# One Mamba-and-experts layer on one core: loops written out, and POOL's marker additions taken away

## The chip, the core and the metric

The kernel runs on one core of a Trainium2 chip. The metric is the device time of one execution in microseconds, and the median of the runs stands for a kernel. TensorE, VectorE, ScalarE, GpSimd and SyncE are called PE, DVE, ACT, POOL and SP here, as in the profile.

## The reference, cut to what matters

The input x is 2 x 128 x 64 x 256. The 64 positions are independent sequences of 128 steps, in 2 batches. The layer is a Mamba block and then eight experts, with a residual around each:

```
x = x + LN(mamba(LN(x)))                       # scan over T = 128, d_inner 512, d_state 16
    h = h * exp(dt * A[:, s]) + dt * u * B[s]  # for each of the 16 states s
    y = sum_s h[s] * C[s] + u * D ;  y = y * silu(z) ;  out = y @ W_out
t = t + sum_e w_e * (relu(bn(relu(bn(LN(t) @ W1_e)) @ W2_e)) @ Wo_e + bo_e)
```

All of it is float32.

## The kernel before

The 64 sequence positions are cut into 32 groups (`NG`) of two positions, which are 512 columns (`G` = 2 batches x 2 positions x 128 steps). The channels lie on the partitions, and the 512 inner channels are 4 chunks (`DC`). The program is a pipeline of 35 bodies, k = -1 to 33. Body k projects group k+1, scans group k, finishes ("mix") group k-1 and runs the experts of group k-2. A body has 16 steps, one for each state s.

Each engine has a program of its own, and its instructions start in the order written there. Engines wait for each other on semaphores. In a step of the scan these are the parts:

- ACT writes the decays `da` (line 481), two chunks at a time.
- PE spreads row B[s] over the partitions (`b_ps`, line 263).
- DVE multiplies (`dbu_ps`, line 713) and scans (`hbuf`, line 723), chunk by chunk. A scan into a half (two chunks) of `hbuf` first waits on `y_moved` until the half's content of two steps ago has been moved.
- POOL multiplies the half by C[s] in place (the product, `hbuf<-hbuf,c_s`, line 845), and starts a transfer that adds it to `yacc` in SBUF (the accumulating transfer, `yacc<-hbuf`, line 856). Such a transfer of a half waits for the product (`hp_done`) and for the transfer of the same half in the step before (`y_moved`).
- SP loads C[s] for the coming step from HBM, spread over the partitions.

`hbuf` has two buffers, by s % 2. POOL does 32 products and 32 accumulating transfers in a body, and besides two gate products (line 867), three whole-tile operations, the small steps of three layer norms, and two accumulating transfers into `dt` (lines 888 and 893). On DVE two large operations stand beside them, `compensate` (line 734, `yacc<-zs,yacc`) and `discretise` (line 762, `dtu<-dtu,dt`, the last of a body).

Before each accumulating transfer POOL does a marker addition: a 128x1 addition into `half_bn` whose result nobody reads (lines 855, 887 and 892). It carries the waits, and the transfer behind it carries none.

`pipeline` (line 179) writes bodies -1 to 2 and 29 to 33 straight into each engine's program. Bodies 3 to 28 are a loop of 13 turns with two bodies each. Within the loop k is a register, so the values that semaphores are compared with are computed by register instructions, and at each turn the engine branches back. The unrolled bodies 2, 29 and 30 do the same work as the bodies of the loop, but for a few parts that the last ones don't need. All five engines have such a loop.

Of the kernel before, what the change touches and what calls it, by code (L numbers as in the profile page):

```python
# [33 lines left out]
NG = NN // GN  # L34
# [17 lines left out]
def build(nc, x, w_in, w_out, w_x, w_dt, wr, w1, w2, wo, bo, vecs, rows, sel, ident, out):  # L52
    ctx = ExitStack()
    with ctx:
        def sb(name, shape, dt=F32):
            return ctx.enter_context(nc.sbuf_tensor(name, shape, dt))
# [26 lines left out]
        consts = sb("consts", [P, 6, TILES])  # L83
        half_bn = sb("half_bn", [P, NE * KC])
# [81 lines left out]
        def two(half):  # L166

            return slice(2 * half, 2 * half + 2)
# [7 lines left out]
        def l3_bank(half):  # L176
            return f_ps[1 + half]

        def pipeline(eng, body):

            body(-1, 1, project=True)
            body(0, 0, project=True, scan=True)
            body(1, 1, project=True, scan=True, mix=True)
            body(2, 0, project=True, scan=True, mix=True, experts=True)
            with eng.Fori(3, NG - 4, 2) as k:
                body(k, 1, project=True, scan=True, mix=True, experts=True)
                body(k + 1, 0, project=True, scan=True, mix=True, experts=True)
            body(NG - 3, 1, project=True, scan=True, mix=True, experts=True)
            body(NG - 2, 0, project=True, scan=True, mix=True, experts=True)
            body(NG - 1, 1, scan=True, mix=True, experts=True)  # L190
            body(NG, 0, mix=True, experts=True)
            body(NG + 1, 1, experts=True)

        def first(k, n):

# [4 lines left out]
        def _(sp):  # L200
# [48 lines left out]
                        sp.wait_ge(y_done, 2 * NE * (q + 1))  # L249
                        sp.dma_start(x_rows(ov, q), tiled(t_acc[par])).then_inc(stored, 16)  # L250

            pipeline(sp, body)
            sp.wait_ge(stored, 16 * NG)


# [1 line left out]
        def _(pe):  # L257
# [204 lines left out]

            pe.wait_ge(w_loaded, 16 * N_W)
            pe.wait_ge(set_dve, 6)
            pipeline(pe, body)


        @block.scalar
        def _(act):
# [191 lines left out]
            act.wait_ge(set_dve, 2)  # L661
            act.activation(a_neg[:, :, :], a_neg[:, :, :], ACT.Exp).then_inc(set_act, 1)
            act.wait_ge(set_dve, 7)
            pipeline(act, body)


        @block.vector
        def _(dve):
# [147 lines left out]
            dve.wait_ge(set_dve, SET_DVE - 1)  # L816
            lo = slice(HALF, P)
            dve.tensor_tensor(bo_s[lo, :], bo_raw[lo, :], bo_s[lo, :].bitcast(F32), ALU.subtract).then_inc(set_dve, 1)
            pipeline(dve, body)


        @block.gpsimd
        def _(pool):
# [12 lines left out]
            def body(k, par, project=False, scan=False, mix=False, experts=False):  # L836
                p, f = k + 1, k - 1
                ahead = project and not (isinstance(k, int) and k == NG - 2)
                def product(g, s, half):
                    i, h = DS * g + s, hbuf[s % 2][:, two(half), :]  # L840
                    if half == 0:
                        pool.wait_ge(c_loaded[s % 2], 8 * DS * g + 16 * (s // 2 + 1))
                    pool.wait_ge(scan_done, DC * i + 2 * half + 2)
                    c = c_s[s % 2][:, :].unsqueeze(1).to_broadcast([P, 2, G])
                    pool.tensor_tensor(h, h, c, ALU.mult).then_inc(hp_done, 1)  # L845

                def add(g, into, s, half):
                    i = DS * g + s
                    y, h = into[:, two(half), :], hbuf[s % 2][:, two(half), :]
                    pool.wait_ge(hp_done, 2 * i + 1 + half)  # L850
                    if s == 0 and half == 0:
                        pool.wait_ge(skip_ready, g + 1)
                    if s > 0:
                        pool.wait_ge(y_moved[half], 16 * i)
                    pool.tensor_tensor(half_bn[:, half:half + 1], consts[:, 0, 0:1], consts[:, 0, 0:1], ALU.add)  # L855
                    pool.dma_start(y, h, accum_op=ALU.add).then_inc(y_moved[half], 16)  # L856

                for s in range(DS):
                    half = s % 2
                    if mix and s == 0:  # L860
                        product(f, DS - 1, 1)
                        add(f, yacc[1 - par], DS - 1, 1)
                    if mix and s in (0, 1):
                        y, z = yacc[1 - par][:, two(half), :], zs[:, two(half), :]
                        pool.wait_ge(y_moved[half], 16 * DS * (f + 1))
                        pool.wait_ge(zs_ready, DC * f + 2 * half + 2)
                        pool.tensor_tensor(y, y, z, ALU.mult).then_inc(gated, 1)  # L867
                    if scan and s > 0:
                        product(k, s - 1, 1)
                        add(k, yacc[par], s - 1, 1)  # L870
                    gamma, beta = (row[:, c:c + DM].unsqueeze(1).to_broadcast([P, TILES, DM])
                                   for c in (R_GAMMA, R_BETA))
                    if mix and s == 4:
                        pool.wait_ge(res_loaded, 16 * (f + 1))
                        pool.tensor_tensor(t_acc[1 - par][:, :, :], t_acc[1 - par][:, :, :], beta,  # L875
                                           ALU.add).then_inc(affine, 1)
                    if mix and s == 7:
                        pool.wait_ge(ln_out[LN_O], f + 1)
                        pool.tensor_tensor(o_n[:, :, :], o_n[:, :, :], gamma, ALU.mult).then_inc(affine, 1)  # L879
                    if mix and s == 8:  # L880
                        pool.wait_ge(affine, 2 * f + 2)
                        pool.tensor_tensor(t_acc[1 - par][:, :, :], t_acc[1 - par][:, :, :], o_n[:, :, :],  # L882
                                           ALU.add).then_inc(t_ready, 1)
                    r = dt[1 - par][:, :, :]
                    if project and s == 10:
                        pool.wait_ge(comp_ready, p + 1)
                        pool.tensor_tensor(half_bn[:, 2:3], consts[:, 0, 0:1], consts[:, 0, 0:1], ALU.add)
                        pool.dma_start(r, yacc[1 - par][:, :, :], accum_op=ALU.add).then_inc(comp_added, 16)
                    if project and s == 12:
                        pool.wait_ge(ln_ready, p + 1)  # L890
                        pool.wait_ge(comp_added, 16 * (p + 1))
                        pool.tensor_tensor(half_bn[:, 3:4], consts[:, 0, 0:1], consts[:, 0, 0:1], ALU.add)
                        pool.dma_start(r, zs[:, :, :], accum_op=ALU.add).then_inc(dt_ready, 16)
                    if mix and s == 6:
                        scale_and_bias(LN_O, f)
                    if ahead and s == 14:
                        scale_and_bias(LN_C, k + 2)
                    if scan:
                        product(k, s, 0)
                        add(k, yacc[par], s, 0)  # L900
                    if mix and s == 9:
                        scale_and_bias(LN_T, f)
# [10 lines left out]
            for layer in range(2):  # L913
# [4 lines left out]
                for step in range(6):  # L918
# [6 lines left out]
                           lambda: pool.tensor_tensor(bias, bias, be, ALU.add))[step]()  # L925
                    ins.then_inc(set_pool, 1)
                    done += 1
            pipeline(pool, body)


# [46 lines left out]
```

## Time and profile before

| | us |
|---|---|
| median of 3 runs | 5041.76 (5032.06 to 5042.22) |
| profiled execution, its device time | 5043.51 |
| its span, first to last instruction | 5041.7 |

| engine | busy us | share of the span |
|---|---|---|
| DVE | 4466.8 | 89% |
| POOL | 4242.4 | 84% |
| PE | 4183.1 | 83% |
| ACT | 3559.9 | 71% |

Busy time counts the record of each instruction. Register, branch and semaphore instructions are not in it. "Idle before" is the time in which an engine had nothing in work ahead of an instruction, and the name behind `<-` is what ended it. "issue" there means that nothing else in the profile explains the idle time. The chain of waits is followed back from the last instruction to what released it, step by step.

### The profile page before, as it was taken

Reading aid. Unit: us, or ns where it says so; the run is one execution under the profiler, and the core shown is the slowest. Engines: PE = TensorE matmul, PEld = TensorE weight load, DVE = VectorE, ACT = ScalarE, POOL = GpSimd, SP = SyncE. Lnnn points to the kernel's source line nnn. Section 1 sums busy time; section 2 is a strip of 40 time slices with the busy share of each in tenths; the row PEclk is TensorE's granted clock in tenths of the full one; section 3 lists DMA queues with packets and bytes.
Section 4 is the critical chain, followed back from the end, with each engine's and each line's share of the span. In section 5 each row is a group of like instructions: output and inputs, shape, how many; then the busy total and the mean of one; then the engine's idle time right before and its main releaser. Section 6 shows DMA issues by size and latency. Waiting matters only on the chain.

```text
span 5041.7 us, 55553 instructions
## 1 busy us (share of the span) xinstructions
PE 4183.1 (83%) x13184; PEld 2425.9 (48%) x13184; DVE 4466.8 (89%) x5290; ACT 3559.9 (71%) x6434; POOL 4242.4 (84%) x3769
## 2 busy tenths in 40 slices
PE   3358888888888888888888888888888888888899
PEld 1125455454555454545455545455544454545455
DVE  4989999989999999899989999899998999999961
ACT  4667777777776777676777777777676777777653
POOL 3898888988988888898988988888888988898960
PEclk7679999999999999999999999999999999999999
DMA  4877778777777877777878778778777878777850
GB/s 137 178 164 170 153 165 174 170 157 167 161 158 171 172 157 170 157 164 168 174 156 171 164 153 173 168 158 172 154 162 164 175 155 170 163 162 166 174 116 9
DMA packets 262675, 802.97 MB, mean 159 GB/s; under 512 B 31264, under 2 KB 31536, under 8 KB 253552
## 3 DMA queue, kind: packets, MB, share of 16 engines
q0 software_dynamic: 156672, 604.05, 60.8%
q1 hardware_dynamic: 105584, 194.39, 13.2%
q8 instruction: 134, 2.20, 0.2%
q14 instruction: 285, 2.33, 0.1%
HBM read 176.52 MB, written 17.83 MB: 39 GB/s over the span
## 4 chain that ended last, share of the span: by engine, by line
POOL 56%; issue 20%; DMA 12%; PE 6%; DVE 3%; ACT 2%; POOLq 1%; SPq 0%; DVEq 0%; ACTq 0%
POOL hbuf L845 36%; DMA yacc<-hbuf 11%; POOL yacc L856 7%; POOL half_bn L855 4%; PE f_ps L268 3%; POOL yacc L867 2%; POOL ln_scale L830 1%; DVE hbuf L723 1%; POOL o_n L879 1%; POOL t_acc L882 1%; PE f_ps L302 1%; PE r_ps L321 1%; POOL t_acc L875 1%; DVE dtu L699 1%; DVE dbu_ps L713 1%
## 5 line engine op out<-in xcount | busy, mean ns | idle before, releaser
L845 POOL TENSOR_TENSOR hbuf<-hbuf,c_s 128x1024 f32<-128x1024 f32 x1024 | 2711.1, 2648 | 54.5 <-DVE hbuf L723 35.1
L723 DVE TENSOR_TENSOR_SCAN hbuf<-da,dbu_ps 128x512 f32<-128x512 f32 x2048 | 2377.8, 1201 | 246.0 <-DMA yacc<-hbuf 223.5
L268 PE MATMUL f_ps<-t_t,w_s 128*128 128x512 f32 x2048 | 1115.7, 681 | 315.1 <-DVE t_acc L681 274.1
L481 ACT ACTIVATE da<-dt,vec 128x508 f32<-128x508 f32 x2048 | 1346.8, 708 | 39.7 <-DVE hbuf L723 23.4
L713 DVE TENSOR_TENSOR dbu_ps<-dtu,b_ps 128x512 f32<-128x512 f32 x2048 | 1315.8, 681 | 45.3 <-issue 35.9
L521 ACT ACTIVATE h<-f_ps,bn 128x512 f32<-128x512 f32 x1024 | 783.6, 769 | 711.1 <-PE f_ps L268 709.1
L302 PE MATMUL f_ps<-wo_s,h 128*128 128x256 f32 x4096 | 1041.7, 383 | 0.9 <-ACT h L521 0.9
L856 POOL DMA_DIRECT2D yacc<-hbuf x1024 | 917.4, 896 | 92.2 <-issue 91.3
L268 PE MATMUL f_ps<-h,w_s 128*128 128x512 f32 x2048 | 953.2, 604 | 23.1 <-DVE t_acc L681 22.4
L302 PEld LDWEIGHTS f_ps<-wo_s,h 128*128 128x128 f32 x4096 | 746.6, 193 | 199.4 <-issue 117.7
L268 PEld LDWEIGHTS f_ps<-t_t,w_s 128*128 128x128 f32 x2048 | 419.8, 212 | 835.7 <-issue 414.0
L321 PE MATMUL r_ps<-x_t,w_in_s 128*128 128x512 f32 x1024 | 535.9, 649 | 113.1 <-DVE dtu L699 88.8
L268 PEld LDWEIGHTS f_ps<-h,w_s 128*128 128x128 f32 x2048 | 380.8, 194 | 429.1 <-issue 363.5
L855 POOL TENSOR_TENSOR half_bn<-consts 128x1 f32<-128x1 f32 x1024 | 303.0, 296 | 297.9 <-DMA yacc<-hbuf 195.4
L681 DVE SCALAR_TENSOR_TENSOR t_acc<-f_ps,wgt,t_acc 128x512 f32<-128x512 f32 x512 | 373.4, 729 | 179.8 <-PE f_ps L303 179.7
L303 PE MATMUL f_ps<-bo_s,sel_r 128*128 128x256 f32 x1024 | 482.8, 471 | 0.0
L321 PEld LDWEIGHTS r_ps<-x_t,w_in_s 128*128 128x128 f32 x1024 | 199.5, 207 | 383.3 <-issue 197.4
L552 ACT ACTIVATE dtu<-r_ps,vec 128x512 f32<-128x512 f32 x128 | 88.0, 687 | 410.8 <-PE r_ps L321 410.8
L263 PE MATMUL b_ps<-rows_r,sel_r 128*128 128x512 f32 x512 | 313.4, 612 | 45.5 <-DVE dbu_ps L713 45.5
L699 DVE SCALAR_TENSOR_TENSOR dtu<-r_ps,vec,dtu 128x508 f32<-128x508 f32 (+2 forms) x384 | 279.4, 728 | 26.3 <-ACT dtu L552 25.8
L310 PE MATMUL r_ps<-w_out_s,yacc 128*128 128x256 f32 x1024 | 246.4, 396 | 15.2 <-DVE dtu L699 14.3
L310 PEld LDWEIGHTS r_ps<-w_out_s,yacc 128*128 128x128 f32 x1024 | 201.3, 199 | 73.7 <-DVE dtu L699 33.4
(90 smaller groups left out, 3613.9 us busy)
## 6 DMA issues: line engine op xcount, KB each, us to landing
yacc<-hbuf POOLq DMA_DIRECT2D x1024, 512.0 KB, 5.7
c_s<-c_hbm SPq DMA_DIRECT2D x512, 256.0 KB, 3.6
dt<-yacc POOLq DMA_DIRECT2D x32, 1024.0 KB, 10.0
dt<-zs POOLq DMA_DIRECT2D x32, 1024.0 KB, 10.1
x_in<-in_x SPq DMA_DIRECT2D x32, 512.0 KB, 5.6
t_acc<-in_x SPq DMA_DIRECT2D x32, 512.0 KB, 7.7
out_y<-t_acc SPq DMA_DIRECT2D x32, 512.0 KB, 5.8
w_s<-in_w SPq DMA_DIRECT2D x2, 2048.0 KB, 10.0
```

The source lines that it names most:

```text
L268: mm = pe.matmul(bank[:, :], w[:, e, c, half * P:(half + 1) * P], act[:, c, :], start=(c == 0), stop=(c == KC - 1))
L302: pe.matmul(out, h2[:, c, tile * P:(tile + 1) * P], wo_s[:, e, c, :], start=(c == 0), stop=False)
L303: mm = pe.matmul(out, sel_r[:, e:e + 1].to_broadcast([P, P]), bo_s[:, :], start=False, stop=True)
L310: mm = pe.matmul(r_ps[:, j * DM:(j + 1) * DM], yacc_f[:, c, tile * P:(tile + 1) * P], w_out_s[:, c, :], start=(c == 0), stop=(c == DC - 1))
L321: mm = pe.matmul(bank, w_in_s[:, c, col:col + P], xt[:, c, :], start=(c == 0), stop=(c == KC - 1))
L481: ins = act.activation(by_time(da[s % 2][:, d, :], 1), by_time(dt[par][:, d, :], 1), ACT.Exp, scale=a_neg[:, d, s:s + 1])
L521: act.activation(h[:, half, :], bank(half)[:, :], ACT.Relu, scale=bn[:, layer, 0, e, half:half + 1], bias=bn[:, layer, 1, e, half:half + 1 ...
L713: dve.tensor_tensor(dbu_ps[:, c % 2, :], dtu[par][:, c, :], b_ps[s % 2][:, :], ALU.mult).then_inc(dbu_done, 1)
L723: dve.tensor_tensor_scan(hbuf[s % 2][:, c, :], da[s % 2][:, c, :], dbu_ps[:, c % 2, :], 0.0, ALU.mult, ALU.add).then_inc(scan_done, 1)
L845: pool.tensor_tensor(h, h, c, ALU.mult).then_inc(hp_done, 1)
L855: pool.tensor_tensor(half_bn[:, half:half + 1], consts[:, 0, 0:1], consts[:, 0, 0:1], ALU.add)
L856: pool.dma_start(y, h, accum_op=ALU.add).then_inc(y_moved[half], 16)
```

## The change

`pipeline` is replaced by `unrolled`, which calls `body` for k = -1 to 33 with k always a plain number, on all five engines. The same bodies are run with the same flags; there are no loop turns, and each semaphore value is a constant. The three marker additions are gone, and the waits that stood ahead of them now stand ahead of the transfers.

```diff
-        def pipeline(eng, body):
-
-            body(-1, 1, project=True)
-            body(0, 0, project=True, scan=True)
-            body(1, 1, project=True, scan=True, mix=True)
-            body(2, 0, project=True, scan=True, mix=True, experts=True)
-            with eng.Fori(3, NG - 4, 2) as k:
-                body(k, 1, project=True, scan=True, mix=True, experts=True)
-                body(k + 1, 0, project=True, scan=True, mix=True, experts=True)
-            body(NG - 3, 1, project=True, scan=True, mix=True, experts=True)
-            body(NG - 2, 0, project=True, scan=True, mix=True, experts=True)
-            body(NG - 1, 1, scan=True, mix=True, experts=True)
-            body(NG, 0, mix=True, experts=True)
-            body(NG + 1, 1, experts=True)
+        def unrolled(body):
+            for k in range(-1, NG + 2):
+                body(k, k % 2, project=k <= NG - 2, scan=0 <= k < NG, mix=1 <= k <= NG, experts=k >= 2)
...
-            pipeline(pe, body)
+            unrolled(body)
...
                     if s > 0:
                         pool.wait_ge(y_moved[half], 16 * i)
-                    pool.tensor_tensor(half_bn[:, half:half + 1], consts[:, 0, 0:1], consts[:, 0, 0:1], ALU.add)
                     pool.dma_start(y, h, accum_op=ALU.add).then_inc(y_moved[half], 16)
...
                         pool.wait_ge(comp_ready, p + 1)
-                        pool.tensor_tensor(half_bn[:, 2:3], consts[:, 0, 0:1], consts[:, 0, 0:1], ALU.add)
                         pool.dma_start(r, yacc[1 - par][:, :, :], accum_op=ALU.add).then_inc(comp_added, 16)
...
                         pool.wait_ge(comp_added, 16 * (p + 1))
-                        pool.tensor_tensor(half_bn[:, 3:4], consts[:, 0, 0:1], consts[:, 0, 0:1], ALU.add)
                         pool.dma_start(r, zs[:, :, :], accum_op=ALU.add).then_inc(dt_ready, 16)
```

On POOL, in the loop, two products with their markers and transfers stand as follows in the order of the program. ISA and REGISTER_ALU are the register instructions, and the names in brackets are the semaphores that were waited for by then.

```order
L843 ISA [waits c_loaded1]
L845 TENSOR_TENSOR hbuf<-hbuf,c_s 128x1024 [waits scan_done]
L850 ISA
L854 REGISTER_ALU [waits hp_done]
L855 TENSOR_TENSOR half_bn<-consts 128x1 [waits y_moved0]
L856 DMA yacc<-hbuf 128x1024
L843 REGISTER_ALU
L845 TENSOR_TENSOR hbuf<-hbuf,c_s 128x1024 [waits scan_done]
L850 REGISTER_ALU
L855 TENSOR_TENSOR half_bn<-consts 128x1 [waits y_moved1,hp_done]
L856 DMA yacc<-hbuf 128x1024
```

In the first half (`y_moved0`) a register instruction comes after the wait for the product; in the second half it comes ahead of both waits. In the changed kernel the same place reads as follows (its lines are numbered 11 lower there).

```order
L834 TENSOR_TENSOR hbuf<-hbuf,c_s 128x1024 [waits scan_done,c_loaded1]
L844 DMA yacc<-hbuf 128x1024 [waits y_moved0,hp_done]
L834 TENSOR_TENSOR hbuf<-hbuf,c_s 128x1024 [waits scan_done]
L844 DMA yacc<-hbuf 128x1024 [waits y_moved1,hp_done]
L834 TENSOR_TENSOR hbuf<-hbuf,c_s 128x1024 [waits scan_done,c_loaded0]
```

Only products and transfers are left, and the transfer has the two waits. Of these the wait for `y_moved` is an instruction of its own on POOL's sequencer, and the wait for `hp_done` is on the transfer itself.

On DVE the end of the loop stands like this, with `discretise` (L762) as the last work of a turn.

```order
L681 SCALAR_TENSOR_TENSOR t_acc<-f_ps,wgt,t_acc 128x2x256 [waits t_ready,w_done,l3_ps]
L760 REGISTER_ALU
L762 TENSOR_TENSOR dtu<-dtu,dt 128x2048 [waits skip_ready,dt_ready]
L185 REGISTER_ALU
L185 COMPARE_AND_BRANCH
```

The branch goes back to the first multiplication (L713) of the next two bodies. In the changed kernel that multiplication, L702 there, follows at once.

```order
L670 SCALAR_TENSOR_TENSOR t_acc<-f_ps,wgt,t_acc 128x2x256 [waits t_ready,w_done,l3_ps]
L751 TENSOR_TENSOR dtu<-dtu,dt 128x2048 [waits skip_ready,dt_ready]
L702 TENSOR_TENSOR dbu_ps<-dtu,b_ps 128x512 [waits scan_done,b_ready,dtu_ready]
L702 TENSOR_TENSOR dbu_ps<-dtu,b_ps 128x512 [waits scan_done]
L712 SCALAR_TENSOR_TENSOR hbuf<-da,dbu_ps 128x512 [waits dbu_done,exp_done,y_moved0]
```

No work changed its place among the work of its engine; what left are register instructions, the branch and the markers.

## Rows read from the trace of the kernel before

**Rows 1.** The page: span, and shares of the chain that ended last.

```profile
span 5041.7 us, 55553 instructions
...
POOL 56%; issue 20%; DMA 12%; PE 6%; DVE 3%; ACT 2%; POOLq 1%; SPq 0%; DVEq 0%; ACTq 0%
```

**Rows 2.** Chain by line, in a stretch of the loop, then in an unrolled one.

```profile
by line: POOL hbuf L845 42.7%; issue 21.4%; DMA yacc<-hbuf 12.6%; POOL yacc L856 7.0%; POOL o_n L879 3.4%; POOL t_acc L882 3.3%; POOL half_bn L855 3.2%; POOL yacc L867 1.7%; POOL t_acc L875 1.7%; POOL ln_scale L830 1.3%; POOLq L843 0.5%; PO
...
by line: issue 18.8%; POOL hbuf L845 14.9%; DVE hbuf L723 12.6%; DMA yacc<-hbuf 6.4%; DVE dbu_ps L713 5.7%; POOL yacc L856 4.7%; DVE dtu L699 4.1%; ACT da L481 4.1%; DVE dtu L762 3.5%; PE f_ps L268 3.4%; DVE t_acc L681 2.7%; PE r_ps L321 2.
```

**Rows 3.** Window, bodies 29, 30: length; PE, PEld, DVE, ACT, POOL busy.

```profile
4435.80:4732.40 296.60, 253.65 (x821) 147.37 (x821) 282.07 (x332) 215.74 (x381) 262.41 (x233) 0.97 0.79 166
```

**Rows 4.** DVE's line 762 (start us, us), ending bodies 1, 2, 28, 30.

```profile
363.60 4.22 DVE L762 TENSOR_TENSOR dtu<-dtu,dt 128x2048 f32<-128x2048 f32 x1
...
512.94 5.23 DVE L762 TENSOR_TENSOR dtu<-dtu,dt 128x2048 f32<-128x2048 f32 x1
...
4435.82 2.27 DVE L762 TENSOR_TENSOR dtu<-dtu,dt 128x2048 f32<-128x2048 f32 x1
...
4732.39 5.20 DVE L762 TENSOR_TENSOR dtu<-dtu,dt 128x2048 f32<-128x2048 f32 x1
```

**Rows 5.** Waits in the loop, 512.9 to 4435.8 us (total, times, longest).

```profile
POOL yacc L856 <- issue: 86.0, 353, 0.3
...
DVE hbuf L723 <- DMA yacc<-hbuf: 187.8, 114, 4.5
DVE dbu_ps L713 <- issue: 35.9, 12, 3.5
```

**Rows 6.** Timeline at a turn: DVE's line 762, POOL's marker, DVE's next multiplication.

```profile
1114.67 2.27 DVE L762 TENSOR_TENSOR dtu<-dtu,dt 128x2048 f32<-128x2048 f32 x1
...
1114.81 2.19 POOL L855 TENSOR_TENSOR half_bn<-consts 128x1 f32<-128x1 f32 x1 [0.16 <-POOL hbuf L845]
...
1119.96 1.29 DVE L713 TENSOR_TENSOR dbu_ps<-dtu,b_ps 128x512 f32<-128x512 f32 x2 [3.01 <-issue]
```

**Rows 7.** Timeline of POOL in the loop, around two markers.

```profile
2501.46 2.67 POOL L845 TENSOR_TENSOR hbuf<-hbuf,c_s 128x1024 f32<-128x1024 f32 x1
2504.30 0.19 POOL L855 TENSOR_TENSOR half_bn<-consts 128x1 f32<-128x1 f32 x1 [0.16 <-POOL hbuf L845]
2504.73 0.90 POOL L856 DMA_DIRECT2D yacc<-hbuf  x1 [0.24 <-issue]
2505.35 2.69 POOL L845 TENSOR_TENSOR hbuf<-hbuf,c_s 128x1024 f32<-128x1024 f32 x1
2508.12 0.19 POOL L855 TENSOR_TENSOR half_bn<-consts 128x1 f32<-128x1 f32 x1
...
2508.87 2.67 POOL L845 TENSOR_TENSOR hbuf<-hbuf,c_s 128x1024 f32<-128x1024 f32 x1
```

**Rows 8.** Timeline of POOL in unrolled body 29, around one marker.

```profile
4466.60 2.68 POOL L845 TENSOR_TENSOR hbuf<-hbuf,c_s 128x1024 f32<-128x1024 f32 x1
4469.36 0.19 POOL L855 TENSOR_TENSOR half_bn<-consts 128x1 f32<-128x1 f32 x1
4469.49 0.88 POOL L856 DMA_DIRECT2D yacc<-hbuf  x1
4470.10 2.66 POOL L845 TENSOR_TENSOR hbuf<-hbuf,c_s 128x1024 f32<-128x1024 f32 x1
```

**Rows 9.** POOL by line (busy, mean ns | idle); line 855's durations (ns min/median/max).

```profile
L856 POOL DMA_DIRECT2D yacc<-hbuf x1024 | 917.4, 896 | 92.2 <-issue 91.3
L855 POOL TENSOR_TENSOR half_bn<-consts 128x1 f32<-128x1 f32 x1024 | 303.0, 296 | 297.9 <-DMA yacc<-hbuf 195.4 <-POOL hbuf L845 58.9
...
L855 POOL TENSOR_TENSOR half_bn<-consts x1024: 192/193/2218, 97.5 to 4870.2; 128x1 f32<-128x1 f32 x171
```

**Rows 10.** The page: DMA queues that carry instructions (packets, MB, share).

```profile
q8 instruction: 134, 2.20, 0.2%
q14 instruction: 285, 2.33, 0.1%
```

More of the change, by code:

```diff
@@ L250, in body @@
                         sp.dma_start(x_rows(ov, q), tiled(t_acc[par])).then_inc(stored, 16)
-            pipeline(sp, body)
+            unrolled(body)
             sp.wait_ge(stored, 16 * NG)
@@ L464, in _ @@
             pe.wait_ge(set_dve, 6)
-            pipeline(pe, body)
+            unrolled(body)
         @block.scalar
@@ L663, in _ @@
             act.wait_ge(set_dve, 7)
-            pipeline(act, body)
+            unrolled(body)
         @block.vector
@@ L818, in _ @@
             dve.tensor_tensor(bo_s[lo, :], bo_raw[lo, :], bo_s[lo, :].bitcast(F32), ALU.subtract).then_inc(set_dve, 1)
-            pipeline(dve, body)
+            unrolled(body)
         @block.gpsimd
@@ L927, in _ @@
                     done += 1
-            pipeline(pool, body)
+            unrolled(body)
 def kernel(x, L0_conv_W_in, L0_conv_W_conv, L0_conv_b_conv, L0_conv_W_xproj, L0_conv_W_dt, L0_conv_b_dt, L0_conv_A_log,
```

## The prediction, written before the changed kernel ran

> **What bounds the kernel now.** I read the page first. Its chain of waits is POOL's for 56% of the span, and 20% is "issue", time that no work explains [rows 1]. Both are what the change is about: markers are POOL's, and register work shows only as "issue".
>
> Then I read the chain by line in two stretches, because the kernel before contains a sample of the unrolled code. Bodies 2, 29 and 30 are written out already. In a stretch of the loop (3000 to 3160 us) POOL's products alone are 42.7% of the chain. In unrolled body 29 (4440 to 4590 us) they are 14.9%, and scans, multiplications and convolutions of DVE and decays of ACT stand beside them [rows 2]. So POOL bounds the loop, and in unrolled code the bound is shared between POOL and DVE. DVE is busy 282.07 of 296.60 us in bodies 29 and 30 [rows 3], which leaves it 7.3 us of idle time per body. No relief of POOL can give more than that in steady state.
>
> **Loops to straight code.** The last DVE operation of each body dates it [rows 4]. Body 2 takes 512.94 - 363.60 = 149.3 us, bodies 29 and 30 take (4732.39 - 4435.82)/2 = 148.3 us, the mean of the three 148.6. The 26 bodies of the loop take (4435.82 - 512.94)/26 = 150.9. The loop so costs 2.24 us per body, or 58 us in all. This is my term for the unrolling, with both its parts in it:
> - The turns. At 12 of them DVE stands for 35.9 us in all, 3.0 each, with nothing to wait for [rows 5]; one is shown at 1119.96 us [rows 6]. Its work behind the turn waits too, so up to 36 us of the 58 come from here.
> - The registers. In the loop POOL takes 2505.35 - 2501.46 = 3.89 us for a first half and 2508.87 - 2505.35 = 3.52 us for a second [rows 7]. In unrolled code a pair takes 4470.10 - 4466.60 = 3.50 us [rows 8]. Each of the 26 x 16 = 416 first halves so loses 0.37 us, 154 us on POOL; the 353 late transfers with 86.0 us of "issue" ahead of them are a part of it [rows 5].
>
> These two numbers also tell what a microsecond on POOL is worth. If the turns account for 36 of the 58 us, 22 us came from 154, a share of 0.14; if they account for nothing, 58 from 154 is 0.38. I take the middle, 0.26. The three unrolled bodies scatter by about 1 us around their mean, so the 58 are known to about 26 us.
>
> **Markers.** The change removes 1024 markers of the scan, and 64 beside the `dt` transfers, which I leave out. In unrolled code the transfer starts 0.13 us after its marker (4469.49 - 4469.36) [rows 8]. If it takes the marker's place it starts 0.13 us earlier, 1024 x 0.13 = 133 us on POOL. Besides, some markers are far longer: the mean is 296 ns, the median 193 and the longest 2218 [rows 9]. The excess is 1024 x 0.103 = 105 us. One such marker takes 2.19 us at 1114.81, beside DVE's line 762, which began at 1114.67 and runs until 1116.94 [rows 6]. The transfers themselves show no such stretching, with a mean of 896 ns [rows 9]. So up to 238 us leave POOL, and with the share of 0.26 that is 62 us of the time (0.14 gives 33, 0.38 gives 90).
>
> I count the long markers' excess in full, since with the marker gone the transfer leaves up to 2 us earlier, whatever the product behind it does.
>
> What the trace doesn't show is an accumulating transfer with a wait of its own. Its price has these bounds. From below, it starts as a marker does, 0.08 us after the product ends (2505.35 + 2.69 = 2508.04, marker at 2508.12) [rows 7]; below that it can't go, since it waits for the product. From above, the sequencer takes it up only when the wait is over, as in the loop's first halves: 0.17 us from the product's end to the marker and 0.43 from there to the transfer (2504.73 - 2504.30), in all 0.60 [rows 7]. Today's unrolled code needs 0.08 + 0.13 = 0.21. I take 0.08, since the nearest row is the marker with the same wait at the same place, and in the changed order the sequencer has nothing to compute between product and transfer.
>
> Of the other engines, PE, ACT and SP lose register work and turns too. I count nothing extra for them: it lies in the period of the unrolled bodies. The waits keep their values and the work its order, and nothing is queued behind a new wait, since the two waits stood ahead of the same transfer already. Straight code must be fetched: instruction queues carry 2.20 + 2.33 MB at 0.3% of the engines' time [rows 10]. The bodies written out show no stall from it, so I put it at nothing. If that cover failed, a stall like a turn's, 3 us, for each of the 134 packets of the larger queue would be some 400 us.
>
> **Sum.** From the profiled execution, 5043.5 - 58 - 62 = 4923 us. Its span is 5041.7 us, 1.8 us lie around it, and the median before is 5041.76, so the profile stands for the runs. With the scatter of both terms, the forecast's own range is 4880 to 4970.
>
> **Rivals.**
> - *DVE bounds unrolled code.* The markers give nothing, only the 58 us of the loop: 4985, with its scatter 4970 to 5015. For it: in unrolled code POOL's products are only 14.9% of the chain [rows 2]. Against it: POOL's products, transfers and accumulating DMA together are still 26% there. Chance 0.20.
> - *The long markers' time only moves.* The product behind the transfer meets the same DVE operation that held the marker (line 762 or 734) and stands in its place, or DVE stands. Then only the 133 us leave POOL: 0.26 x 133 = 35, and the time is 5043.5 - 58 - 35 = 4951, still in the forecast's own range. For it: line 762 took 2.27 us where the marker stood at 1114.81 [rows 6], and 5.23 and 5.20 us at the ends of unrolled bodies 2 and 30 [rows 4], where DVE was the one that stood. Against it: that time of DVE is in the period of the unrolled bodies already. Chance 0.17. The Trainium skill (SBUF — State Buffer, "Who interferes with whom") says that a VectorE operation with two SBUF inputs and a GpSimd operation that reads SBUF exclude each other for the whole instruction; by that rule the two durations of line 762 agree, and this rival's time would be the one to expect.
> - *POOL is worth more than 0.26.* In the loop DVE waits 187.8 us for accumulating transfers [rows 5], 7.2 per body, and each leaves earlier now. If the relief removed all of DVE's idle time in 32 bodies, 7.3 x 32 = 234 us would go. Half of that gives 5043.5 - 58 - 117 = 4868. Chance 0.13, for 4830 to 4880.
> - *The transfer's own wait is dear (slower than before).* Place: POOL between product and transfer. At the upper bound each transfer starts 0.60 - 0.21 = 0.39 us later than today in unrolled code, 1024 x 0.39 = 399 us on POOL, at 0.26 104 us. The time would be 5043.5 - 58 + 104 = 5090. It decides from 58 / (1024 x 0.26) = 0.22 us per transfer. For it: the row with 0.43 us exists. Against it: there the sequencer had register work after its wait. Chance 0.06.
> - *Nothing changes.* The 2.24 us per body would be a difference of the bodies' neighbours, not of the code: 5032 to 5052. Against it: 12 turns with 3.0 us each must go. Chance 0.04.
>
> **How the numbers follow.** The forecast has the remaining 0.40. The time is 4923. From 4860 to 5010 the range leaves out the dear wait (0.06), no change (0.04), and the outer parts of the first and third rivals (about 0.08). A difference of 0.2%, 10 us, is about what a measurement can tell from none. Faster by more has 0.40 + 0.20 + 0.17 + 0.13 = 0.90, within it 0.04, and slower 0.06.
>
> **What would show it.** No engine should have idle time of 1 us or more by "issue" where bodies 4, 6, ... ended a turn. POOL's first and second halves should both take 3.35 to 3.40 us from product to product where nothing waits. A transfer should start 0.1 us after its product ends; with 0.4 or more the dear wait is true. The distance between two runs of DVE's line 762 (now 751) should be about 147 us. If DVE's wait for accumulating transfers shrinks below 3 us per body, the third rival is right. If it stays and POOL only idles more, the first is. I am wrong if the period stays at 150, or if long stalls by "issue" appear in the middle of bodies.

## The result: 4947.7 us, 1.8% faster

The changed kernel takes 4947.67 us (median of 4 runs, 4942.01 to 4951.49), the kernel before 5038.69 in the same series. The ratio is 0.982, 95% interval 0.9803 to 0.9837. The forecast was 4923 with 4880 to 4970 as its own range. So the size was foreseen within 25 us. The runs below show that this was luck: of the two terms of its sum, one was far too large and the other too small.

The profiled execution took 4947.23 us. Page of the changed kernel: span, busy time, chain by engine, two groups of POOL (busy us, mean ns | idle before, and what ended it), and the instruction queues:

```profile
span 4945.0 us, 45551 instructions
...
PE 4125.9 (83%) x13184; PEld 2397.2 (48%) x13184; DVE 4477.6 (91%) x5290; ACT 3561.6 (72%) x6434; POOL 3992.4 (81%) x2681
...
DVE 26%; POOL 23%; issue 16%; ACT 12%; DMA 12%; PE 11%; SPq 0%; POOLq 0%; DVEq 0%; ACTq 0%
...
L834 POOL TENSOR_TENSOR hbuf<-hbuf,c_s 128x1024 f32<-128x1024 f32 x1024 | 2724.9, 2661 | 26.2 <-DVE hbuf L712 25.6
...
L844 POOL DMA_DIRECT2D yacc<-hbuf x1024 | 907.0, 886 | 555.2 <-POOL hbuf L834 281.8 <-DMA yacc<-hbuf 253.3 <-issue 13.9
...
q8 instruction: 103, 1.69, 0.1%
q14 instruction: 148, 1.21, 0.1%
```

POOL's share of the chain fell from 56% [rows 1] to 23%, and DVE is first with 26%: the bound is now shared, as unrolled body 29 had shown before. The chain by line in 3000 to 3160 us answers to the loop's [rows 2]; the products there went from 42.7% to 15.1%:

```profile
by line: issue 16.7%; POOL hbuf L834 15.1%; DVE hbuf L712 11.7%; DMA yacc<-hbuf 11.5%; DVE dbu_ps L702 5.8%; DVE dtu L751 3.9%; DVE dtu L688 3.8%; POOL yacc L844 3.4%; ACT da L470 3.0%; DVE t_acc L670 3.0%; PE r_ps L299 3.0%; PE f_ps L257 2
```

The instruction queues carry less than before [rows 10]. DVE's waits hold no "issue" above 0.4 us, where the loop had 35.9 us in 12 turns [rows 5]. On POOL nine transfers start 1.54 us late with nothing in the profile to explain it, one in every third body, near its end; what holds them is not shown. These are POOL's waits of that kind (total, times, longest), and DVE's for accumulating transfers, over the whole span:

```profile
POOL yacc L844 <- issue: 13.9, 9, 1.5
...
DVE hbuf L712 <- DMA yacc<-hbuf: 173.7, 140, 4.5
```

DVE's last operation of a body, line 751 now, begins at 508.43 us for body 2 and at 4338.64 us for body 28, against 512.94 and 4435.82 [rows 4]. The 26 bodies between take 147.3 us each, and took 150.9.

### The profile page after: what moved, and what is told of

It is laid out like the page before. It is cut to its first block, busy times and chain, and to the rows that moved or that the text cites. A ratio compares the mean times of both kernels' runs of the same rounds, so it can differ in the third digit from the quotient of the medians.

```text
span 4945.0 us, 45551 instructions
## 1 busy us (share of the span) xinstructions
PE 4125.9 (83%) x13184; PEld 2397.2 (48%) x13184; DVE 4477.6 (91%) x5290; ACT 3561.6 (72%) x6434; POOL 3992.4 (81%) x2681
## 4 chain that ended last, share of the span: by engine, by line
DVE 26%; POOL 23%; issue 16%; ACT 12%; DMA 12%; PE 11%; SPq 0%; POOLq 0%; DVEq 0%; ACTq 0%
POOL hbuf L834 15%; DMA yacc<-hbuf 12%; DVE hbuf L712 11%; DVE dbu_ps L702 6%; DVE dtu L688 4%; PE f_ps L257 4%; ACT da L470 3%; POOL yacc L844 3%; PE r_ps L310 2%; PE r_ps L299 2%; DVE t_acc L670 2%; ACT dtu L590 2%; DVE dtu L751 2%; PE f_ps L291 1%; POOL o_n L867 1%
## 5 line engine op out<-in xcount | busy, mean ns | idle before, releaser
L834 POOL TENSOR_TENSOR hbuf<-hbuf,c_s 128x1024 f32<-128x1024 f32 x1024 | 2724.9, 2661 | 26.2 <-DVE hbuf L712 25.6
L712 DVE TENSOR_TENSOR_SCAN hbuf<-da,dbu_ps 128x512 f32<-128x512 f32 x2048 | 2377.6, 1201 | 181.8 <-DMA yacc<-hbuf 173.7
L844 POOL DMA_DIRECT2D yacc<-hbuf x1024 | 907.0, 886 | 555.2 <-POOL hbuf L834 281.8
L257 PE MATMUL f_ps<-t_t,w_s 128*128 128x512 f32 x2048 | 1088.6, 667 | 297.3 <-DVE t_acc L670 273.4
L702 DVE TENSOR_TENSOR dbu_ps<-dtu,b_ps 128x512 f32<-128x512 f32 x2048 | 1315.6, 681 | 2.7 <-PE b_ps L252 0.7
L257 PE MATMUL f_ps<-h,w_s 128*128 128x512 f32 x2048 | 937.8, 595 | 27.9 <-DVE t_acc L670 27.1
L292 PEld LDWEIGHTS f_ps<-bo_s,sel_r 128*128 128x128 f32 x1024 | 196.9, 192 | 27.6
```

Source lines behind the costliest of these rows:

```text
L257: mm = pe.matmul(bank[:, :], w[:, e, c, half * P:(half + 1) * P], act[:, c, :], start=(c == 0), stop=(c == KC - 1))
L292: mm = pe.matmul(out, sel_r[:, e:e + 1].to_broadcast([P, P]), bo_s[:, :], start=False, stop=True)
L702: dve.tensor_tensor(dbu_ps[:, c % 2, :], dtu[par][:, c, :], b_ps[s % 2][:, :], ALU.mult).then_inc(dbu_done, 1)
L712: dve.tensor_tensor_scan(hbuf[s % 2][:, c, :], da[s % 2][:, c, :], dbu_ps[:, c % 2, :], 0.0, ALU.mult, ALU.add).then_inc(scan_done, 1)
```

## The experiments

Times of different series are compared by their ratio to the kernel before, which ran beside each. A difference of ratios is turned into us with 5041.8 us. One ratio is known to about 0.0013, a difference of two to about 0.0018, which is 9 us.

Two theories came first. A takes the prediction's split: unrolling gives its 58 us and the markers the rest. B puts the whole gain down to the unrolling.

**One half of the change alone.** All engines unrolled, the markers kept (the line is shown for POOL; the other four engines have the same):

```diff
-            pipeline(pool, body)
+            unrolled(body)
```

> All bodies written out on all five engines, the marker additions kept. Theory A (the prediction's two terms are both real): the unrolling alone gives its 58 us, so about 4983 (4965 to 5000), and the period of line 762 is 148.6 us; the markers give the other 30 to 40. Theory B (the markers gave nothing, since a transfer now starts 0.30 us after its product where the marker and the transfer needed 0.21): as the changed kernel, 4948 within 12, period 147.3. In both no idle time of 1 us or more by issue is left on DVE.

Measured: 5035.78 us, ratio 0.9992 (0.9983 to 1.0001). Unrolling alone gives nothing that can be measured. Both theories fell. The turns had gone, so something took their time. DVE's groups show what (busy us, mean ns; the first line is the kernel before, and line 766 is the same operation in this run):

```profile
L762 DVE TENSOR_TENSOR dtu<-dtu,dt 128x2048 f32<-128x2048 f32 x32 | 83.6, 2613 | 14.8 <-DMA dt<-zs 14.8
...
L766 DVE TENSOR_TENSOR dtu<-dtu,dt 128x2048 f32<-128x2048 f32 x32 | 154.9, 4840 | 14.8 <-DMA dt<-zs 14.8
```

In the loop this operation took 2.27 us, as at 4435.82 [rows 4]; its sum over 32 bodies was 83.6 us. Here it takes 5.2 to 5.3 us in 27 of them, 154.9 in sum: 71 us more of DVE.

**How line 762 loses.** Timelines of DVE and POOL at the end of a body (start us, us, engine, line). First the kernel before, in the loop:

```profile
2311.99 1.82 DVE L755 TENSOR_TENSOR wgt<-lg,sm 128x16 f32<-128x16 f32 x1
...
2321.22 2.27 DVE L762 TENSOR_TENSOR dtu<-dtu,dt 128x2048 f32<-128x2048 f32 x1
...
2318.53 2.69 POOL L845 TENSOR_TENSOR hbuf<-hbuf,c_s 128x1024 f32<-128x1024 f32 x1
2321.38 2.17 POOL L855 TENSOR_TENSOR half_bn<-consts 128x1 f32<-128x1 f32 x1 [0.16 <-POOL hbuf L845]
```

Unrolled with markers:

```profile
2310.12 2.36 DVE L759 TENSOR_TENSOR wgt<-lg,sm 128x16 f32<-128x16 f32 x1
...
2319.90 5.28 DVE L766 TENSOR_TENSOR dtu<-dtu,dt 128x2048 f32<-128x2048 f32 x1
...
2310.09 2.36 POOL L849 TENSOR_TENSOR hbuf<-hbuf,c_s 128x1024 f32<-128x1024 f32 x1
...
2316.82 2.69 POOL L849 TENSOR_TENSOR hbuf<-hbuf,c_s 128x1024 f32<-128x1024 f32 x1
2319.58 0.19 POOL L859 TENSOR_TENSOR half_bn<-consts 128x1 f32<-128x1 f32 x1
2319.75 0.89 POOL L860 DMA_DIRECT2D yacc<-hbuf  x1
2320.35 2.67 POOL L849 TENSOR_TENSOR hbuf<-hbuf,c_s 128x1024 f32<-128x1024 f32 x1
```

The changed kernel:

```profile
2129.17 2.27 DVE L751 TENSOR_TENSOR dtu<-dtu,dt 128x2048 f32<-128x2048 f32 x1
...
2122.68 2.66 POOL L834 TENSOR_TENSOR hbuf<-hbuf,c_s 128x1024 f32<-128x1024 f32 x1
2125.63 0.89 POOL L844 DMA_DIRECT2D yacc<-hbuf  x1 [0.30 <-POOL hbuf L834]
2126.25 2.67 POOL L834 TENSOR_TENSOR hbuf<-hbuf,c_s 128x1024 f32<-128x1024 f32 x1
2129.22 0.89 POOL L844 DMA_DIRECT2D yacc<-hbuf  x1 [0.30 <-POOL hbuf L834]
2129.84 3.83 POOL L834 TENSOR_TENSOR hbuf<-hbuf,c_s 128x1024 f32<-128x1024 f32 x1
```

Read these as a race. The small DVE operation `wgt<-lg,sm` stands until a product of POOL ends: unrolled with markers the two end together, at 2312.48 and 2312.45. So DVE and POOL leave this point in step. From there DVE works 7.42 us without a wait to line 762, in all three kernels. What POOL does then depends on its pace:
- In the loop, where 0.24 us of "issue" stand ahead of a first half's transfer [rows 7], its product ends at 2321.22, just as line 762 begins. Line 762 runs, and the marker stands 2.17 us.
- Unrolled with markers, POOL is faster. Its transfer begins at 2319.75, 0.15 us before line 766. Line 766 then stands through the issue and the next product, 5.28 us. The transfer is 0.15 to 0.24 us ahead in all 27 such bodies.
- In the changed kernel the transfer begins 0.30 us after its product, at 2129.22, which is 0.05 us after line 751. Line 751 takes 2.27 us, and now POOL's product stands, 3.83 us.

Unrolled with markers, two bodies go the other way by themselves. POOL's transfer has 0.72 us of "issue" ahead of it in one and 0.50 in the other, begins after line 766, and line 766 takes 2.27 and 2.28 us. The first of the two:

```profile
1418.69 2.27 DVE L766 TENSOR_TENSOR dtu<-dtu,dt 128x2048 f32<-128x2048 f32 x1
...
1419.27 0.89 POOL L860 DMA_DIRECT2D yacc<-hbuf  x1 [0.72 <-issue]
```

In the changed kernel line 751 doesn't win everywhere. In the profiled execution it takes 2.3 us in 20 of 32 bodies and 2.7 to 4.5 us in 12. In 11 of the 12 `wgt<-lg,sm` was not held (0.17 us), so DVE came early and line 751 began beside a running product. A second profiled execution of the same kernel has only four such bodies. The two groups in the first, then in the second:

```profile
L751 DVE TENSOR_TENSOR dtu<-dtu,dt 128x2048 f32<-128x2048 f32 x32 | 93.1, 2908 | 14.8 <-DMA dt<-zs 14.8
...
L744 DVE TENSOR_TENSOR wgt<-lg,sm 128x16 f32<-128x16 f32 x32 | 47.4, 1482 | 1.1
...
L751 DVE TENSOR_TENSOR dtu<-dtu,dt 128x2048 f32<-128x2048 f32 x32 | 80.3, 2509 | 14.8 <-DMA dt<-zs 14.8
...
L744 DVE TENSOR_TENSOR wgt<-lg,sm 128x16 f32<-128x16 f32 x32 | 63.1, 1973 | 1.1
```

What line 751 loses in such bodies `wgt<-lg,sm` has saved, and the times agree (4947.23 and 4947.98 us).

So theory C: the order of a transfer's issue and of line 762 at the body's end, a matter of 0.2 us, decides who stands 2 to 3 us in each body, and when it is DVE the time pays for it. So far this is a reading; the runs below test it. The Trainium skill (SBUF — State Buffer, "Who interferes with whom") says that the order of issue decides which of the two engines blocks, and that the later one blocks fully; the marker's 2.17 us and the product's 3.83, both of the later side, agree with that. Its pairing of such an operation with a GpSimd instruction that reads SBUF would let line 766, at 2319.90, go ahead of the product at 2320.35; here the measurement decides, and the side that won is the one whose transfer had been taken up before.

**Markers that read nothing.** The same unrolled code, each marker a constant written to one column (shown for the scan; the two beside the `dt` transfers alike):

```diff
-                    pool.tensor_tensor(half_bn[:, half:half + 1], consts[:, 0, 0:1], consts[:, 0, 0:1], ALU.add)
+                    pool.memset(half_bn[:, half:half + 1], 0.0)
```

> All bodies written out, the marker additions replaced by a one-column memset of the same place with the same waits: it reads nothing from SBUF. Theory A (what the markers cost is their long stretches beside DVE's lines 734 and 762): no marker is over 0.5 us long, a transfer starts 0.2 us after its product, and the time is that of the changed kernel or up to 25 us less, 4923 to 4950. Theory B (markers of no kind matter): 4948 within 12, the same as with the additions kept.

Measured: 4979.91 us, 0.9879 (0.9864 to 0.9894). The transfer starts 0.09 us after its product, so line 766 still loses (147.8 us in sum), and yet 57 us are gone. They go with POOL's pace: from a product's start to its transfer's end the 1024 pairs take 172 us less (3991 and not 4163, added up from the traces).

**The own wait made longer.** In the changed kernel the two waits ahead of a transfer change places, so that the one for the product comes last:

```diff
-                    pool.wait_ge(hp_done, 2 * i + 1 + half)
...
                     if s > 0:
                         pool.wait_ge(y_moved[half], 16 * i)
+                    pool.wait_ge(hp_done, 2 * i + 1 + half)
                     pool.dma_start(y, h, accum_op=ALU.add).then_inc(y_moved[half], 16)
```

> The changed kernel with the two waits of an accumulating transfer in the other order, so that the wait for the product is an instruction of the sequencer and the transfer itself carries the wait for the transfer before. If the sequencer then takes the transfer up only after the product (the upper bound of the prediction), it starts 0.5 to 0.6 us after the product and POOL loses 0.2 to 0.3 us per pair: at 0.26 of that, 53 to 80 us, 5000 to 5030. If the order of the waits is without effect on the start (0.30 us), the time is 4948 within 12.

Measured: 4999.83 us, 0.9915 (0.9901 to 0.9928). The transfer starts 0.54 us after its product in most cases:

```profile
L844 POOL DMA_DIRECT2D yacc<-hbuf x1024 | 905.3, 884 | 698.7 <-POOL hbuf L834 488.8 <-DMA yacc<-hbuf 181.6 <-issue 17.8
```

The idle time that POOL's own product ended is 488.8 us against 281.8. The own wait has a price, and the order in which two waits are written sets it.

**The changed kernel again**, in the same series.

> The changed kernel once more, beside the other three on one chip, as what they are compared with. Both theories: 4948 within 10.

Measured: 4947.98 us, 0.9818 (0.9804 to 0.9831).

**Theory C tested: line 762 earlier.** Only its place among DVE's instructions changes. In the last step of a body it now goes ahead of the weighing `t_acc<-f_ps,wgt,t_acc`, which had stood directly before it:

```diff
+                    if project and s == DS - 1:
+                        discretise()
                     if experts and s % 2 == 1 and s < DS - 1:
                         weigh(q, par, s // 2 + 1, 0)
                     elif mix and s == DS - 1:
                         weigh(f, 1 - par, 0, 0)
...
-                    if project and s == DS - 1:
-                        discretise()
```

In unrolled code with markers:

> Unrolled code with its markers, and the last DVE operation of a body (dtu<-dtu,dt, line 762 of the kernel before) put ahead of the weighing that now stands before it, so that it starts some 0.5 us earlier against POOL. Theory C, the race: in the unrolled kernel with markers POOL's transfer issue began 0.15 to 0.24 us before this operation, which then stood 5.2 us; starting earlier, it takes 2.3 us, its sum over 32 bodies falls from 155 to about 80 us, and the time from 5036 to about 4985 (4965 to 5010). Rival: the unrolling's gain went somewhere else, and the length of this operation costs nothing because DVE would wait anyway: 5036, within 12 us, whatever the operation lasts.

Measured: 4966.51 us, 0.984 (0.9827 to 0.9853). Groups and timeline of this kernel:

```profile
L766 DVE TENSOR_TENSOR dtu<-dtu,dt 128x2048 f32<-128x2048 f32 x32 | 79.2, 2474 | 14.9 <-DMA dt<-zs 14.9
...
L849 POOL TENSOR_TENSOR hbuf<-hbuf,c_s 128x1024 f32<-128x1024 f32 x1024 | 2690.0, 2627 | 30.5 <-DVE hbuf L727 28.9
L860 POOL DMA_DIRECT2D yacc<-hbuf x1024 | 915.6, 894 | 27.3 <-issue 26.0
L859 POOL TENSOR_TENSOR half_bn<-consts 128x1 f32<-128x1 f32 x1024 | 315.9, 308 | 300.2 <-DMA yacc<-hbuf 227.9
```

```profile
2289.15 2.38 DVE L766 TENSOR_TENSOR dtu<-dtu,dt 128x2048 f32<-128x2048 f32 x1
...
2286.70 2.68 POOL L849 TENSOR_TENSOR hbuf<-hbuf,c_s 128x1024 f32<-128x1024 f32 x1
2289.46 2.13 POOL L859 TENSOR_TENSOR half_bn<-consts 128x1 f32<-128x1 f32 x1
```

Line 766 begins while the product ahead of the marker still runs, takes 0.1 us more than alone (2.38 and not 2.27), and the marker stands. Its sum fell by 75.7 us (154.9 to 79.2), and the ratio by 0.0152, which is 77 us: one for one.

The same move with markers that read nothing:

> Unrolled code, markers that write a constant and read nothing from SBUF, and the same operation put ahead of the weighing. Theory C, the race: the operation's sum falls from 148 to about 80 us and the time from 4980 to about 4930 (4910 to 4950), below the changed kernel, since here the transfer starts 0.09 us after its product and not 0.30. Rival: no effect of this operation, 4980 within 12 us.

Measured: 4912.61 us, 0.9737 (0.9724 to 0.9749), the fastest kernel together with a variant below, 0.8% ahead of the changed one. The sum fell by 69.9 us (147.8 to 77.9), the ratio by 0.0142, 72 us: one for one again.

As a control, the same move in the kernel before, with its loop:

> The kernel before, loop and markers as they are, with only the operation dtu<-dtu,dt put ahead of the weighing, the same edit as in the two kernels before it. Theory C, the race: in the loop the operation already takes 2.3 us (its sum over 32 bodies is 84 us, of which 10 are to be had), so the edit gives 0 to 10 us: 5030 to 5045 beside 5040. Rival: the edit helps by itself, by bringing the next body's first multiplication forward, whoever wins the race: then it gives the same 70 to 77 us here, 4965.

Measured: 5035.7 us, 0.9993 (0.9984 to 1.0002). Where line 762 had won already, the move gives nothing that can be measured. Its sum is 89.4 us there and was 83.6, as it now begins 0.6 us before a product ends, so some 6 us of a gain of its own could be hidden; the rival's 70 could not. What the move decides is the race.

**Which operation counts.** `compensate` (`yacc<-zs,yacc`, step 9) has two inputs in SBUF as well and stands up to 5.2 us. Both operations ahead of the weighing, in the changed kernel:

```diff
+                    if project and s == DS - 1:
+                        discretise()
+                    if project and s == 9:
+                        compensate()
                     if experts and s % 2 == 1 and s < DS - 1:
...
-                    if project and s == 9:
-                        compensate()
-                    if project and s == DS - 1:
-                        discretise()
```

> The changed kernel with both operations of DVE that have two inputs in SBUF (dtu<-dtu,dt of step 15 and yacc<-zs,yacc of step 9) put ahead of the weighing. Theory C: what is left of their standing is 80 - 73 = 7 us for the first and 130 - 74 = 56 us for the second, so the time can fall by 0 to 60 us, 4900 to 4945, if the new place meets no transfer issue. Rival: the weighing comes later for TensorE and the new places meet other issues: 4948 or later, up to 4980.

Measured: 4954.47 us, 0.9814 (0.9802 to 0.9827), no difference to 0.9818, though `compensate` fell from 130 to 102 us. And with markers that read nothing:

> Unrolled, markers that write a constant, and both operations of DVE with two inputs in SBUF ahead of the weighing. If only what stands at the end of a body costs time, as the last try in the changed kernel says: the time doesn't move, 4912 within 10 us. If the 117 - 74 = 43 us that yacc<-zs,yacc stands in the middle of the bodies count too: 4870 to 4895.

Measured: 4910.66 us, 0.9745 (0.9732 to 0.9758) against 0.9737. DVE's group and wait, with `compensate` behind the weighing:

```profile
L738 DVE SCALAR_TENSOR_TENSOR yacc<-zs,yacc 128x2048 f32<-128x2048 f32 x32 | 116.9, 3652 | 11.6 <-ACT zs L637 11.6
...
DVE hbuf L727 <- DMA yacc<-hbuf: 135.5, 98, 4.5
```

and ahead of it:

```profile
L738 DVE SCALAR_TENSOR_TENSOR yacc<-zs,yacc 128x2048 f32<-128x2048 f32 x32 | 77.5, 2421 | 23.6 <-ACT zs L637 23.5
...
DVE hbuf L727 <- DMA yacc<-hbuf: 210.3, 129, 4.6
```

The operation gives back 39 us, and the weighing waits 48 us less for TensorE (160.2 and not 208.5). Both come out again as 75 us more of waiting for accumulating transfers and 12 for ACT (23.5 and not 11.6). So in the middle of a body DVE seems to be early for those transfers anyway, while at its end, by the runs above, it is not.

**Turns and registers apart.** Four bodies in a turn, so 7 turns fewer, and bodies 27 and 28 written out besides:

```diff
-            with eng.Fori(3, NG - 4, 2) as k:
-                body(k, 1, project=True, scan=True, mix=True, experts=True)
-                body(k + 1, 0, project=True, scan=True, mix=True, experts=True)
+            with eng.Fori(3, NG - 6, 4) as k:
+                for n in range(4):
+                    body(k + n, (1 + n) % 2, project=True, scan=True, mix=True, experts=True)
+            body(NG - 5, 1, project=True, scan=True, mix=True, experts=True)
+            body(NG - 4, 0, project=True, scan=True, mix=True, experts=True)
```

> The kernel before with four bodies in a turn of the loop and not two: 6 turns and not 13 on all engines, two more bodies written out, markers and waits as before. If the turns as such cost time: 7 turns fewer at 2.5 to 3.0 us each, 17 to 21 us off, 5020. If the race decides and the turn only sets who is late for it, the time doesn't follow the number of turns: the operation dtu<-dtu,dt stands 5.2 us in bodies that do not begin behind a turn, and what the turns give is lost there, 5030 to 5045.

Measured: 5019.7 us, 0.9947 (0.9933 to 0.9961), 27 us for 7 turns and the two bodies. Line 762 takes 2.3 us in all bodies of this loop, whether a turn is next or not, and 5.3 and 5.2 us at the ends of bodies 27 and 28, now written out. So it is not the turn that lets it win; what else is in the loop and not in the written-out bodies is the register work. The second theory, that a turn's gain is lost again at line 762, falls.

All engines but POOL unrolled, with line 762 ahead of the weighing:

> The programs of SP, PE, ACT and DVE written out, POOL's left in its loop with its register work, markers kept, the operation put ahead of the weighing. All of the unrolling was worth 0.984 in this order. If the turns of DVE and PE carry it (four bodies in a turn gave 27 us for 7 turns, 3.8 each, so 50 us for 13): 0.988 to 0.991, some 4990. If POOL's register work carries it: 0.996 or more, 5020 to 5040.

Measured: 5000.68 us, 0.9921 (0.9907 to 0.9934), between the two expectations. Beside the control (0.9993) the other engines' unrolling gives 0.0072, 36 us. POOL's, from here to 0.984, gives 0.0081, 41 us; some 10 of these go with the moved operation, which in this run begins 0.6 us before a product's end and takes 89.7 us in sum, against 79.2 there.

**A delay that didn't delay.** Four small writes on DVE ahead of line 751 in the changed kernel, meant to make it lose:

```diff
+        lag = sb("lag", [P, 4, 4])
...
                 def discretise():
+                    for n in range(4):
+                        dve.memset(lag[:, n, :], 0.0)
                     dve.wait_ge(dt_ready, 16 * (p + 1))
```

> The changed kernel with four writes of 4 columns each on DVE ahead of dtu<-dtu,dt, which delay it by some 0.25 us and do nothing else. Theory C, the race: the transfer issue now begins some 0.2 us before the operation, which then stands 5 us in most bodies; its sum grows from 80 to 93 us to 140 or more, and the time from 4948 to 4995 or more. Rival: the delay costs what it lasts, 32 x 0.25 = 8 us: 4956.

Measured: 4961.66 us, 0.9846 (0.9833 to 0.986), 14 us more than the changed kernel. DVE and POOL there:

```profile
2135.88 0.72 DVE L671 SCALAR_TENSOR_TENSOR t_acc<-f_ps,wgt,t_acc 128x512 f32<-128x512 f32 x1
2136.55 0.07 DVE L751 MEMSET lag<- 128x4 f32 x2
2136.57 2.28 DVE L754 TENSOR_TENSOR dtu<-dtu,dt 128x2048 f32<-128x2048 f32 x1
...
2133.60 2.66 POOL L837 TENSOR_TENSOR hbuf<-hbuf,c_s 128x1024 f32<-128x1024 f32 x1
2136.55 0.89 POOL L847 DMA_DIRECT2D yacc<-hbuf  x1 [0.30 <-POOL hbuf L837]
```

The writes lie beside the end of the weighing. Line 754 begins 0.69 us after the weighing does (2136.57 - 2135.88), where it was 0.64 (2129.17 - 2128.53). So this run says nothing on a delay of 0.25 us, and what its 14 us are is not shown. It does narrow the edge: with the transfer 0.02 us ahead, line 754 still wins, and at 0.15 it lost.

## Why the prediction was right in size and wrong in its terms

That the sum came within 25 us is luck: it took 58 and 62 us, and the same two steps measured 4 and 88.

**What bounds the kernel** held: POOL in the loop, POOL and DVE together in unrolled code.

**The unrolling, 58 us, failed.** Its parts, taken where line 762 doesn't lose, were even too small: 36 us for the engines besides POOL, as much as the "up to 36" of the turns, and 41 for POOL's unrolling, where the sum had 22. With the 4 us of the control, from 1 to 0.9993, that is 81 (1 to 0.984). But unrolling alone makes line 762 stand, which costs 77 us (0.984 to 0.9992), and 4 are left. The step that failed is reading the period of a wholly unrolled kernel from bodies 2, 29 and 30. They were the mean of 149.3, 147.1 and 149.5 us. In the kernel with only the loop gone the 26 bodies take 150.5 each. The rows had the cause in them, 5.23 and 5.20 us [rows 4], and the prediction set it aside as already in the period. That holds for two of the three bodies only. The period runs from one start of line 762 to the next, so body 2's holds the 4.22 us at 363.60 and body 30's holds this:

```profile
4582.90 5.28 DVE L762 TENSOR_TENSOR dtu<-dtu,dt 128x2048 f32<-128x2048 f32 x1
```

Body 29's, the shortest by 2.2 us, begins with the loop's last, 2.27 us at 4435.82. The other 1 us, from 149.4 to 150.5, stays open. The rival by which nothing changes gave this half's time: the turns went, and the time stayed.

**The markers, 62 us, failed as a mechanism.** Between the two kernels that differ by them the gain is 0.9992 - 0.9818, or 88 us. Most of that is DVE's: the transfer, now 0.09 us later than with a marker (0.30 against 0.21), loses the race to line 751 in most bodies, whose sum falls from 154.9 to 93.1 or 80.3 us, and moving line 766 with the markers in place brought 77 us by itself. Where line 762 mostly wins with and without markers, taking them away gives 0.984 - 0.9818, 11 us, about as much as can be measured. This split is read from the series of runs; no run keeps the markers out and lets line 751 lose. The three parts:
- *The transfer's own wait.* 0.08 us was taken, 0.30 is measured in both halves (the idle 0.30 at 2129.22). So the transfer starts 0.09 us later than behind a marker, not 0.13 us earlier. The step that failed is taking the row of a marker for a transfer with the same wait: the transfer starts 0.22 us later after its product than the marker did.
- *The excess of the long markers*, 105 us, was counted in full. In part it moved, as the second rival said: the product behind the transfer stands in the marker's place, as at 2129.84. Products take 2724.9 us against 2690.0 with markers and line 766 earlier, 35 us more, and 95 and not 63 of them more than 2.75 us. Some 90 us more, 1024 x 0.09, went into the later start.
- *POOL's worth*, 0.26, was about right. From a product's start to its transfer's end the 1024 pairs take, added up from the traces, 4197 us with markers and 4032 with markers that read nothing, both with line 766 earlier, 4187 in the changed kernel and 4343 with the swapped waits. The first step is 165 us for 52 of time (0.984 to 0.9737), that from 4187 to 4343 is 155 for 49 (0.9818 to 0.9915), a share of 0.32 each. Where line 766 loses both times it is 172 for 57, or 0.33. But the 238 us that were to leave POOL were 10 (4197 to 4187), and against unrolled code with markers and line 766 in its old place (4163) the pairs take 24 us more.

**The rivals.** The second (4951) came nearest to the time, and its mechanism is what the products show in part, but its 133 us were not there either. DVE as the only bound (4985) is contradicted by the 52 and 49 us that POOL's pace still moves. The dear wait is real in kind: at 0.54 us, near the 0.60 that were its upper end, it costs 49 us over the changed kernel. But line 751 wins there as well (79 us in sum), and the time is 4999.83, not 5090.

**What was to show it.** On DVE, ACT and PE's matmuls no "issue" of 1 us or more is left, and the period of 147 us came. On POOL the nine of 1.54 us stand near the ends of bodies, some of which ended turns; 13.9 us in all, they change little. The 3.35 to 3.40 us from product to product did not: it is 3.57 (2126.25 - 2122.68). With markers that read nothing it is 3.39:

```profile
2385.55 2.68 POOL L849 TENSOR_TENSOR hbuf<-hbuf,c_s 128x1024 f32<-128x1024 f32 x1
2388.29 0.10 POOL L859 MEMSET half_bn<- 128x1 f32 x1
2388.33 0.88 POOL L860 DMA_DIRECT2D yacc<-hbuf  x1
2388.94 2.66 POOL L849 TENSOR_TENSOR hbuf<-hbuf,c_s 128x1024 f32<-128x1024 f32 x1
```

DVE's wait for accumulating transfers is 5.4 us per body (173.7 / 32), neither under 3 nor at the loop's 7.2.

One reading of a row was wrong, without a part in the sum: the larger instruction queue is the one with 285 packets and 2.33 MB [rows 10], not the one with 134.

What stays open: a loop without markers wasn't tried, so the markers' part is known for unrolled code alone. What holds line 762 back isn't in the trace, the transfer's issue itself or the product behind it, taken up before its record begins.

## What to carry to other kernels

A few written-out bodies beside a loop are no sample of the written-out kernel where two engines meet at fixed points: read which of them stands in each body, not only the mean period. When an edit shifts an engine by tenths of a microsecond, look for long operations of another engine near that place, and test who comes first by moving one instruction, since here the move of one instruction was worth 77 us where unrolling alone gave 4. If a transfer needs a carrier for its waits, one that reads nothing from SBUF (the transfer starts 0.09 us after its product) was better here than one that does (0.21) and better than the transfer itself (0.30).

## What the runs showed of the hardware that was not expected

- In unrolled code an accumulating transfer with its own waits started 0.30 us after the product in most cases, 0.54 with the same two waits in the other order, 0.21 behind a marker addition and 0.09 behind a constant write.
- A VectorE operation with two SBUF inputs that began 0.15 us after such a transfer's issue had begun stood until the product behind it was done (5.28 us); one that began 0.05 us before it, or up to 0.02 us after, took 2.28. For `compensate` the edge can be read closer, in the loop kernel with line 762 ahead of the weighing, in bodies where no product ran as it began: where the issue was 0.12 to 0.20 us ahead it took 5.2 to 5.3 us, and from 0.12 ahead to 0.09 behind it took 2.28 to 2.29. Body 0 is an exception: there the issue was 0.47 us ahead, and `compensate` took 2.27 while the product behind stood, 4.30 us.
- A 128x16 operation (`wgt<-lg,sm`, 0.18 us alone) took 2.36 us, as long as the product beside it, and so set the step between two engines for the next 7 us.
